# A recurrent layer whose slot table is rearranged: token mixes earlier, projections and channel mix one piece per slot

### What does this kernel compute?

```python
xn = _ln(x, ln1_w, ln1_b)
sx = _token_shift(xn, state[:, i1])
xxx = jnp.tanh((xn + sx * maa_x) @ maa_w1).reshape(b, l, 5, 1, EXTRA_MAA)
xxx = jnp.matmul(xxx, maa_w2).reshape(b, l, 5, E)
x5 = xn[:, :, None] + sx[:, :, None] * (maa_stack + xxx)            # token mixes
w = jnp.exp(-jnp.exp(time_decay + jnp.tanh(x5[:, :, 1] @ decay_w1) @ decay_w2))
r, k, v = x5[:, :, 3] @ Wr.T, x5[:, :, 0] @ Wk.T, x5[:, :, 2] @ Wv.T # projections
g = jax.nn.silu(x5[:, :, 4] @ Wg.T)
def step(s, rkvw):
    a = k_t[:, :, :, None] * v_t[:, :, None, :]
    out = jnp.einsum('bhk,bhkd->bhd', r_t, u * a + s)
    return (a + w_t[:, :, :, None] * s, out)
_, outs = jax.lax.scan(step, s0, xs)
...
x = x + att * g @ Wo.T
xn2 = _ln(x, ln2_w, ln2_b)                                           # channel mix
sx2 = _token_shift(xn2, state[:, i0])
xk, xr = xn2 + sx2 * ffn_maa_k, xn2 + sx2 * ffn_maa_r
rr = jax.nn.sigmoid(xr @ ffn_Wr.T)
kk = jnp.square(jax.nn.relu(xk @ ffn_Wk.T))
x = x + rr * (kk @ ffn_Wv.T)
```

### Which lines change?

Another table of slots; no piece of work is added or left out. In the table the third number of a piece is its part (`X_mix` 0 to 4; projection column c; half) and the first is the sample relative to the round's.

```diff
-            7: [("X_mix", 1, 1), ("wo", -1, 0, 1)], 8: [("G", 0, 1, 0)], 9: [("G", 0, 1, 1), ("G_out", 0, 1)],
-            10: [("X_mix", 1, 2), ("wo", -1, 1, 0)], 11: [("wo", -1, 1, 1), ("k_stat", -1)],
-            12: [("P_zk", 1, 0)], 13: [("X_mix", 1, 3), ("P_zk", 1, 1)], 14: [("P_zk", 1, 2), ("k_norm", -1)],
-            15: [("k_turn", -1, 0)], 16: [("X_mix", 1, 4), ("k_turn", -1, 1), ("P_vr", 1, 0, 0), ("k_shift", -1)],
-            17: [("P_vr", 1, 0, 1), ("P_low", 1, 0), ("P_shift", 1, 0), ("k_xk", -1), ("k_xr", -1)], 18: [("P_vr", 1, 1, 0)],
-            19: [("P_vr", 1, 1, 1), ("P_low", 1, 1), ("P_shift", 1, 1)], 20: [("fk", -1, 0, 0), ("s0c", 1)], 21: [("fk", -1, 0, 1)],
-            22: [("fk", -1, 1, 0), ("X_stat", 2)], 23: [("fk", -1, 1, 1)], 24: [("fr", -1, 0, 0)],
-            25: [("fr", -1, 0, 1), ("X_norm", 2)], 26: [("fr", -1, 1, 0), ("fr", -1, 1, 1)],
-            27: [("X_turn", 2), ("fv", -1, 0, 0)], 28: [("fv", -1, 0, 1), ("X_shift", 2)], 29: [("P_vr", 1, 2, 0)],
-            30: [("P_vr", 1, 2, 1), ("P_low", 1, 2), ("P_shift", 1, 2)], 31: [("fv", -1, 1, 0), ("fv", -1, 1, 1)],
+            7: [("X_mix", 1, 1), ("wo", -1, 0, 1)], 8: [("G", 0, 1, 0)], 9: [("X_mix", 1, 2), ("G", 0, 1, 1), ("G_out", 0, 1)],
+            10: [("wo", -1, 1, 0)], 11: [("X_mix", 1, 3), ("wo", -1, 1, 1), ("k_stat", -1)],
+            12: [("P_zk", 1, 0)], 13: [("X_mix", 1, 4), ("P_zk", 1, 1)], 14: [("P_zk", 1, 2), ("k_norm", -1)],
+            15: [("k_turn", -1, 0), ("P_vr", 1, 0, 0)],
+            16: [("k_turn", -1, 1), ("P_vr", 1, 0, 1), ("P_low", 1, 0), ("P_shift", 1, 0), ("k_shift", -1)],
+            17: [("P_vr", 1, 1, 0), ("k_xk", -1), ("k_xr", -1)], 18: [("P_vr", 1, 1, 1), ("P_low", 1, 1), ("P_shift", 1, 1)],
+            19: [("P_vr", 1, 2, 0)], 20: [("P_vr", 1, 2, 1), ("s0c", 1)], 21: [("fk", -1, 0, 0)],
+            22: [("fk", -1, 0, 1), ("P_low", 1, 2), ("P_shift", 1, 2), ("X_stat", 2)], 23: [("fk", -1, 1, 0)],
+            24: [("fk", -1, 1, 1)], 25: [("fr", -1, 0, 0), ("X_norm", 2)], 26: [("fr", -1, 0, 1)],
+            27: [("X_turn", 2), ("fr", -1, 1, 0)], 28: [("fr", -1, 1, 1), ("X_shift", 2)],
+            29: [("fv", -1, 0, 0)], 30: [("fv", -1, 0, 1)], 31: [("fv", -1, 1, 0), ("fv", -1, 1, 1)],
```

### What did one profiled run look like?

The page is one execution under the profiler, slowest core; times in us unless marked ns, Lnnn a source line. Parts: engine busy times, 40 slices in busy tenths (PEclk is TensorE's granted clock), DMA queues, the critical chain, the costliest instruction groups (busy, mean ns, idle before and its releaser), DMA issues. The chain is left out here.

```text
span 3521.0 us, 59882 instructions
## 1 busy us (share of the span) xinstructions
PE 3189.0 (91%) x18432; PEld 2277.5 (65%) x18432; DVE 2339.3 (66%) x4518; ACT 1234.6 (35%) x3438; POOL 1428.5 (41%) x1447
## 2 busy tenths in 40 slices
PE   6899999999999999999988788888888699999999
PEld 4565555555555556555644566666666499999998
DVE  4888988888879788888895556555555433333333
ACT  2223223223222222232223566666666422222221
POOL 2656456555655465556552344443444100000000
PEclk8899999999999999999989999999999799999999
DMA  4000110010001000110011311101110110010000
GB/s 142 11 23 25 31 29 10 27 30 29 9 26 31 29 10 28 29 31 8 24 66 43 109 44 42 48 31 48 42 36 25 64 36 36 36 36 36 36 30 24
DMA packets 95086, 127.73 MB, mean 36 GB/s; under 512 B 21568, under 2 KB 46912, under 8 KB 94880
## 3 DMA queue, kind: packets, MB, share of 16 engines
q1 hardware_dynamic: 94880, 125.21, 10.9%
HBM read 83.22 MB, written 25.17 MB: 31 GB/s over the span
## 5 line engine op out<-in xcount | busy, mean ns | idle before, releaser
L626 POOL TENSOR_TENSOR st<-st,r_ 128x512 f32<-128x512 f32 x512 | 694.4, 1362 | 808.1 <-DVE st L612 808.1
L612 DVE TENSOR_TENSOR_SCAN st<-w_,kv 128x512 f32<-128x512 f32 x512 | 764.4, 1495 | 0.0
L414 PE MATMUL bank<-x,W 128*128 128x256 f32 x2048 | 546.8, 414 | 0.0
L414 PEld LDWEIGHTS bank<-x,W 128*128 128x128 f32 x2048 | 395.5, 203 | 109.1 <-issue 36.8
L1376 POOL TENSOR_SCALAR sc<-sc,rden 128x256 f32<-128x256 f32 x512 | 253.3, 507 | 464.2 <-DVE rden L1349 464.2
L596 DVE TENSOR_TENSOR kv<-bank,k_ 128x510 f32<-128x510 f32 x512 | 343.8, 674 | 114.8 <-PE bank L538 101.9
L538 PEld LDWEIGHTS bank<-vhl,toall 64*128 64x128 f32 x1024 | 151.6, 192 | 313.2 <-issue 150.2
L1696 DVE CAST glh<-gl 128x256 fp32r<-128x256 f32 x256 | 76.6, 299 | 413.0 <-ACT gl L1686 413.0
L1330 DVE CUSTOM_DVE_ANT_0 sc<-bank,mneg 128x256 f32<-128x256 f32 x512 | 195.4, 418 | 203.3 <-PE bank L1287 188.7
L538 PE MATMUL bank<-vhl,toall 64*128 64x256 f32 x1024 | 256.1, 340 | 81.2 <-DVE kv L596 81.0
L1686 ACT ACTIVATE gl<-bank,fcb 128x256 f32<-128x256 f32 x256 | 121.4, 474 | 534.3 <-PE bank L1110 521.3
(11 more groups left out here) (178 smaller groups left out, 6444.7 us busy)
## 6 DMA issues: line engine op xcount, KB each, us to landing
W<-in_w_b SPq DMA_DIRECT2D x12, 1024.0 KB, 8.9
x_t<-in_x SPq DMA_DIRECT2D x16, 512.0 KB, 3.7
vhl<-vhi SPq DMA_DIRECT2D x256, 32.0 KB, 1.8
vhl<-vlo SPq DMA_DIRECT2D x256, 32.0 KB, 1.8
x<-in_x SPq DMA_DIRECT2D x16, 512.0 KB, 3.9
scratch<-xk SPq DMA_DIRECT2D x16, 512.0 KB, 2.9
h_in<-scratch SPq DMA_DIRECT2D x16, 512.0 KB, 3.6
cx<-in_ctxt SPq DMA_DIRECT2D x16, 512.0 KB, 3.7
```

What stands on the lines that cost most here:

```text
L414: last = pe.matmul(bank[:, half * T:(half + 1) * T], W[:, wt, i, c * 128:(c + 1) * 128], x5[:, g, i, :], start=(i == 0), stop=(i == EC - 1))
L612: dve.tensor_tensor_scan(st[:, n % NRING].rearrange("p c t -> p (c t)"), w_[:, par, two, :].rearrange("p c t -> p (c t)"), kv[:, n % NKV]. ...
L626: pool.tensor_tensor(st[:, n % NRING], st[:, n % NRING], r_[:, par, 2 * cp:2 * cp + 2, :], ALU.mult).then_inc(S_POOL.sem, 1)
```

### What were the times without the change?

| | before |
|---|---|
| median of three runs | 3520.12 us (3518.39 to 3523.9) |
| profiled execution: time | 3522.76 us |
| profiled execution: span | 3521.0 us |
| TensorE busy | 3189.0 us (91%) |
| VectorE busy | 2339.3 us (66%) |
| GpSimd busy | 1428.5 us (41%) |
| ScalarE busy | 1234.6 us (35%) |
| mean granted clock of TensorE | 0.955 |

### What happened to the run time?

The edit cost 0.8% of the run time.

The changed kernel is slower: 3553.38 us, the median of five runs (3548.22 to 3561.74), beside 3523.9 us for the kernel before in the same comparison (five runs, 3518.39 to 3538.78). The ratio is 1.008, 95% interval 1.0051 to 1.011; the two ranges do not overlap. The profiled execution of after has a span of 3551.6 us, TensorE busy for 3176.2 us (3189.0 before) and a mean granted clock of 0.961 (0.955 before). So TensorE does the same work in less busy time, at a higher clock, and still ends later.

A forecast was written before the change was run, and what follows sets the result against it. TensorE was taken to bound the rounds; -3.0 us of low-clock gain plus 1.6 us of new waits gave -1.4 us a round, over 15 rounds -21 us: 3499 us, range 3462 to 3530 us.

The forecast's parts named there:

- gain of 3.0 us a round at the low clock: Behind the wait before the channel mix's transposes: 2.6 us from moving the last token mix, 0.4 us from earlier clock recovery.
- 1.6 us of new waits: At the round's end, without fillers: 0.9 us between value product halves, plus 0.3 and 0.4 us at two other handovers.
- priced that mix at 1.13 us: Last token mix, moved to slot 13: 1.13 us at full clock instead of 3.77, saving 2.6 us a round.
- a clock that recovers sooner: Stretch behind the first wait, then holding dense projections: the clock is back a little sooner, estimated at 0.4 us.
- The wait ahead of the first transposes: Before the channel mix's transposes, TensorE's 2.25 us wait for the normalised rows was to stay.
- The closer token mixes: They should just fit, since VectorE's evictions finish about when the next mix is due; no cost counted.
- between the halves of the value product: At the round's end, the second half needs its bank emptied: VectorE's eviction 0.69 us, about 0.1 us each way, 0.9 us.
- The smaller two: Two more handovers through the channel mix's one bank lose their cover, estimated at 0.3 and 0.4 us.
- The other side: Round-end waits lower the clock; value product at half speed, some 3 us more, net +1.6 us, 3544 us; slower 0.22.

### Why was the prediction wrong?

It forecast 3499 us, 21 us less, from a gain of 3.0 us a round at the low clock against 1.6 us of new waits. Measured were 3553.38 beside 3523.9 us, 29.5 us more. By the terms of its sum, the rounds measured -0.9 us for the gain, +1.5 for the new waits at the round's end, and +1.3 for a wait that the sum does not have: about +2.0 us a round (27.5 us in 14 rounds) instead of -1.4.

**Main cause of the outcome.** TensorE, which bounds the rounds, got 39.5 us of new idle time in 14 rounds, 2.8 us a round, against 12.0 us of busy time saved. Of the idle time 21.0 us are handovers of the channel mix's one bank, now that its pieces follow each other without fillers, and 18.4 us are waits for VectorE behind the projections. Part by part: with the token mixes moved alone the kernel took 3532.55 us, ratio 0.9999 to before; with the third projection column and the channel mix rearranged as well it took 3566.17 us, ratio 1.0115, and the 14 rounds were 24.7 us longer, 22.4 of it idle time. Bringing the first two projection columns forward, the rest of the change (with the tail up to a slot earlier), took 10.6 us of that back in the profiled rounds: the waits for VectorE rose by 19.4 us, but the second transposes wait no more (6.4 us) and TensorE's busy time fell by 23.2 us. So the cost that was forecast came at about its size, and the gain that was to outweigh it did not come: the mixes gave nothing alone, and most of what the earlier columns gave went into the new wait for VectorE. With 1.25 us of VectorE's work left out of each round and the value product's second half in a bank of its own, the idle time fell from 128.8 to 101.9 us and the time to 3518.9 us, ratio 0.9984; with the bank alone it was 1.0054. Part of that was a higher clock, as the busy time fell by 11.9 us too.

**Step that failed: VectorE behind the projections was left out.** The prediction looked at VectorE only at the token mixes and at the round's end. The table puts the eviction of the first projection column ahead of the shift of the channel mix, where before the shift came a slot earlier and ran between two idle spells of VectorE. Behind the column VectorE now has eviction, shift, a product, a scan, two channel-mix inputs and the product that TensorE needs: 8.4 us in one run instead of 4.6, with the first of the two inputs at 2.66 us instead of 1.66. TensorE has less than that to do until it needs the product, and waits 1.50 us in every round, where it waited up to 1.41 us before, and 0.20 us in the round that the prediction read. Moving 1.66 us of this work two slots on gave nothing (1.0075, waits of 1.96 and 0.51 us instead), though the moved piece itself became 1.0 us longer there; taking 1.25 us away left 0.32 us of each wait. With the first columns where they were before, the waits for VectorE over the 14 rounds were 44.3 us, as in the kernel before (45.3), instead of 63.7. No run put only the shift back ahead of the eviction, so what the order of these two alone is worth is not shown.

**Step that failed: the gain at the low clock was sized from one round.** The prediction took 3.0 us a round from a stretch of 10.5 us at a granted clock of 0.52, in which the last token mix took 3.77 us, and priced that mix at 1.13 us elsewhere. Both numbers were off, and this is the larger of the two misses. The rounds of the kernel before are not alike: two of them, in the view by stretch,

```profile
302.92:415.56 112.64, 107.85 (x513) 66.01 (x512) 99.55 (x129) 32.96 (x97) 63.31 (x50) 0.97 0.08 25
763.38:878.96 115.58, 110.78 (x513) 67.81 (x513) 99.05 (x129) 33.08 (x97) 63.34 (x50) 0.94 0.08 24
```

have the same idle time, 4.8 us, and differ by 2.9 us of busy time at another clock. The round that the prediction read was of the second kind, and 5 of the 14 are. The mix took 3.77 us in five of the rounds and 2.16 to 2.48 us in the other nine. And the mix itself costs 1.99 us at full clock, not 1.13: the row of 1.13 us is of a mix whose products run in pairs, and the last one has no partner. Its sum over all rounds, from the groups of TensorE's instructions between 200 and 1800 us, of before and then of after:

```profile
L314 PE MATMUL bank<-dhh,d2m 32*128 32x256 f32 x112 | 39.8, 511 | 0.0
```

```profile
L314 PE MATMUL bank<-dhh,d2m 32*128 32x256 f32 x112 | 27.8, 387 | 0.0
```

That is 12.0 us, 0.9 a round, and as much as TensorE's whole busy time fell; of the 0.4 us forecast for a clock that recovers sooner nothing is left in the sum of the rounds. The 3.0 us together were more than three times too much. With the mixes moved alone even the 0.9 us were lost again to a new wait of the second transposes and to low clock.

**What held.** The wait ahead of the first transposes stayed (31.6 us in both). The closer token mixes fit: moved alone they gave 0.9999, and no wait stands between them. The handovers at the round's end were sized well: 0.79 us a round between the halves of the value product against 0.9 forecast (VectorE's eviction took 0.69 us in both kernels), and with those of the key product and ahead of the value product, less what the reset product saved, 1.5 us a round against 1.6. The smaller two were put at 0.3 and 0.4 us without a row; that they came so near is in part luck.

**The other side as it was named.** The prediction's way to a slower kernel was a clock that falls at the round's end, 3544 us. The time came near that number by chance, not by that way: the granted clock rose from 0.955 to 0.961. In two trials the clock did cost: with the first column's half put back behind the second transposes (3594.91 us, ratio 1.0175), and with the first two columns where they were and the rest changed (3566.17 us, 1.0115), TensorE's busy time was 26.5 and 23.2 us above the changed kernel's.

### What carries over to other kernels?

When pieces of one engine are packed closer, follow the other engines' program order through the same slots: a short piece that used to fill a gap can end up behind a piece that waits, and the run of work behind it decides when the first engine goes on. Moving work inside such a run helped nothing here; look for what can leave it or be done ahead of it. Take waits over whole rounds of both kernels, not over equal times. And before a gain is read from one round of a loop, compare the length and the granted clock of all rounds, and price a piece from a row of the same piece.

### What did the runs show of the hardware?

**The clock differs between rounds of the same work.** Of the kernel before, two rounds of 112.64 and 115.58 us have the same idle time (4.8 us) and a granted clock of 0.97 and 0.94. Over 14 rounds TensorE's busy time for the same work was 1505.65 us (second channel-mix input two slots later) to 1536.05 us (first column's half put back) in kernels that differ only in the table, and the idle spell of 2.26 us ahead of the transposes is in all of them. What stands right behind it goes with the difference. In the four kernels with a projection's dense products there the busy time was 1497.64 to 1519.10 us, and the low stretch was 4.0 us in a round of the changed kernel. In the three with a second short wait there it was 1530.33 to 1536.05 us; two of these seven, the changed kernel and the one with its first column's half put back, differ in that piece alone, by 26.5 us. In one of the three (token mixes moved alone, wait of 0.39 us) TensorE was granted 0.53, about the lower of its two levels (1.2 of 2.4 GHz), over the 6.8 us behind the idle spell:

```profile
348.20:355.00 6.80, 6.35 (x19) 4.67 (x20) 3.59 (x3) 2.42 (x9) 2.36 (x2) 0.53 0.00 1
```

**One of four short VectorE instructions took three times as long beside a GpSimd one.** The four instructions of the first channel-mix input took 1.66 us before and 2.66 us after. One of the four took 1489 ns, the others about 470, while GpSimd's product ran beside them (1.42 us from 949.93):

```profile
L821 DVE SCALAR_TENSOR_TENSOR xk<-xl,va,xn x4: 459/472/1489, 949.8 to 952.0; 128x256 f32<-128x256 f32 x4
```

In the changed kernel this input took 2.65 to 2.67 us in all 14 rounds, in the kernel before 1.66 or 1.67. In the rows it now stands right behind a scan, and the end of that scan (949.86) releases GpSimd's product; before, it stood right behind the column's eviction. This 1.0 us lies in the run of work that TensorE waits for; no run took it out alone. The Trainium skill, "SBUF — State Buffer", section "Who interferes with whom", says that a VectorE instruction with two SBUF inputs contends with a GpSimd instruction that reads SBUF, and calls the port pair that the two share an exclusive lock. The trace agrees: both inputs (L821) are SBUF tensors, and the long one is longer by about 1.0 us, within the 1.42 us of GpSimd's.

**Small products in pairs.** Eight records of the paired token mixes take 1.13 us, eight of the last one 1.99 us at full clock, with the same shape and nearly the same mean duration in the rows (400 and 387 ns over the 14 rounds). The paired ones use two different strips of 32 rows, and two banks. The Trainium skill, "TensorEngine Tiling (Array Packing)", section "Overview", describes the array as several independent smaller ones for such shapes; the two times agree with pairs running side by side (1.13 beside 1.99 us for eight), which no run here isolated.
